# A fused attention and expert block: value products in column groups, two experts in row groups, exponents 1024 wide

**Profile.** One profiled execution on the slowest core, in us unless ns is written; L12 is line 12 of the kernel. 1 busy time (PEld: TensorE's weight loads), 2 busy tenths in 40 slices (PEclk: granted clock), 3 DMA queues, 4 the chain that ended last, 5 costly groups with the idle time before them and its releaser, 6 DMA issues.

```text
span 394.5 us, 6873 instructions
## 1 busy us (share of the span) xinstructions
PE 363.8 (92%) x2523; PEld 155.6 (39%) x2548; DVE 309.0 (78%) x540; ACT 318.7 (81%) x497; POOL 129.7 (33%) x124
## 2 busy tenths in 40 slices
PE   0399799999999999999999999999999999999985
PEld 0243123544334334444443434444434344444443
DVE  4568898999988879899999997999977830263934
ACT  1557746877899999778789999869889988788893
POOL 2354787101026950002200777202312683002000
PEclk9999779999999999999999999999999999999998
DMA  8000352000000000003050000000000000000001
GB/s 291 3 5 0 103 174 58 2 2 3 0 0 2 1 2 0 6 12 109 1 161 36 19 1 28 2 1 28 2 0 2 0 0 2 2 0 2 0 2 54
DMA packets 8400, 10.99 MB, mean 28 GB/s; under 512 B 1528, under 2 KB 5968, under 8 KB 8368
## 3 DMA queue, kind: packets, MB, share of 16 engines
q1 hardware_dynamic: 7920, 10.18, 8.0%
q10 hardware_dynamic: 448, 0.38, 0.3%
HBM read 9.39 MB, written 1.13 MB: 27 GB/s over the span
## 4 chain that ended last, share of the span: by engine, by line
PE 70%; ACT 12%; DVE 9%; issue 4%; DMA 3%; POOL 2%; SPq 0%; DVEq 0%; ACTq 0%; POOLq 0%
PE psum L505 8%; PE psum L602 8%; PE psum L606 7%; PE psum L491 7%; PE psum L604 7%; PE psum L519 6%; ACT L685 5%; PE psum L575 4%; ACT probs L770 4%; PE psum L620 3%; PE psum L632 3%; DVE hid L1100 2%; DVE half_max L1042 2%; PE psum L624 2%; PE psum L639 2%
## 5 line engine op out<-in xcount | busy, mean ns | idle before, releaser
L1042 DVE TENSOR_REDUCE half_max<-psum 128x1 f32<-128x512 f32 x256 | 165.4, 684 | 25.3 <-PE psum L491 24.3
L770 ACT ACTIVATE probs<-psum 128x512 f16<-128x512 f32 x256 | 139.1, 597 | 35.2 <-PE psum L505 27.4
L685 ACT ACT_TABLE_LOAD x60 | 77.0, 1283 | 3.8 <-issue 2.8
L491 PE MATMUL psum<-k_all,q_all 32*128 32x512 f16 x256 | 65.3, 397 | 3.9 <-DVE half_max L1042 3.3
L505 PE MATMUL psum<-q_less,k_all 32*128 32x512 f16 x256 | 60.5, 383 | 2.5 <-ACT probs L770 1.5
L602 PE MATMUL psum<-hid,w_hi 128*128 128x512 f16 x160 | 61.2, 382 | 1.4 <-DVE hid L1100 0.3
L604 PE MATMUL psum<-hid,w_hi 128*128 128x512 f16 x160 | 60.9, 381 | 0.0
L606 PE MATMUL psum<-hid,w_lo 128*128 128x512 f16 x160 | 60.8, 380 | 0.0
L1306 POOL CAST g<-g 128x512 f16<-128x512 f32 x32 | 21.4, 670 | 95.0 <-ACT g L789 89.6
L519 PEld LDWEIGHTS psum<-v_all,probs 128*128 128x128 f16 x1024 | 39.3, 96 | 31.4 <-issue 15.6
L1310 POOL TENSOR_TENSOR g<-g,g 128x512 f16<-128x512 f32 x32 | 43.7, 1367 | 2.2
(11 more groups left out here) (150 smaller groups left out, 475.7 us busy)
## 6 DMA issues: line engine op xcount, KB each, us to landing
mask<-choice_rows SPq DMA_DIRECT2D x32, 128.0 KB, 3.6
route_w<-weight_rows SPq DMA_DIRECT2D x4, 512.0 KB, 3.8
beta<-in_w SPq DMA_DIRECT2D x1, 768.0 KB, 6.5
out<-cur SPq DMA_DIRECT2D x3, 256.0 KB, 2.0
x_tok<-in_x SPq DMA_DIRECT2D x2, 256.0 KB, 4.5
alpha<-in_w SPq DMA_DIRECT2D x1, 512.0 KB, 7.3
w<-in_w SPq DMA_DIRECT2D x1, 384.0 KB, 7.7
w<-in_w ACTq DMA_DIRECT2D x1, 336.0 KB, 4.3
```

The source lines that it names most:

```text
L491: mm(psum[:, MAXB + i, :], q_all[r, u, t * P:(t + 1) * P], k_all[r, u, half * 512:(half + 1) * 512], start=True, stop=True).then_inc(*pe0. ...
L685: nc.scalar.add_instruction(mybir.InstLoadActFuncSet(name=nc.get_next_instruction_name(), act_func_set_id=sets[0], engine=mybir.EngineType ...
L770: nc.scalar.activation(probs[:, slot, i, :], psum[:, XB + i, :], ACT.Exp, scale=HD ** -0.5).then_inc(*act0.one("exp", U, n, i))
L1042: V.tensor_reduce(half_max[:, pr, n // 2, i, n % 2:n % 2 + 1], psum[:, MAXB + i, :], AXX, ALU.max).then_inc(*vec0.one("max", U, n, i))
```

**Starting point.**

| | before |
|---|---|
| time, median of 3 runs | 396.11 us |
| the profiled execution: its own time | 396.46 us |
| its span | 394.5 us |
| TensorE matmul busy (PE) | 363.8 us, 92% |
| VectorE busy (DVE) | 309.0 us, 78% |
| ScalarE busy (ACT) | 318.7 us, 81% |
| of that, 60 table loads | 77.0 us |
| GpSimd busy (POOL) | 129.7 us, 33% |
| chain that ended last, by engine | PE 70%, ACT 12%, DVE 9% |

**Task.**

```python
def _L0_attn_ref(x, w_qkv, b_qkv, w_proj, b_proj):      # x (2, 1024, 128), 8 heads of 16
    q, k, v = (heads(t) for t in jnp.split(x @ w_qkv + b_qkv, 3, axis=-1))
    scores = jnp.einsum('bhqd,bhkd->bhqk', q, k) * scale
    attn = jax.nn.softmax(scores, axis=-1)
    out = jnp.einsum('bhqk,bhkd->bhqd', attn, v)
    return out.transpose(0, 2, 1, 3).reshape(B, S, D) @ w_proj + b_proj
...
# the ffn, 2048 tokens of width 128, E = 8 experts of H = 64 hidden units, K = 2 chosen
logits = _gelu(xf @ w_r1 + b_r1) @ w_r2 + b_r2
top_p, top_i = jax.lax.top_k(jax.nn.softmax(logits, axis=-1), K)
top_p = top_p / jnp.sum(top_p, axis=-1, keepdims=True)
for _ in range(2):
    ctx = jnp.concatenate([integrated, v], axis=-1)
    shared_ctrl = _gelu(ctx @ w_s1 + b_s1) @ w_s2 + b_s2      # 3 * 128 wide: alpha, beta, gate
    x_shared, v_shared = _inl(shared_ctrl, integrated, v, mu)
    hidden = _gelu(jnp.einsum('tc,tch->th', ctx_e, expert_w1[flat_idx]) + b1)
    ctrl = jnp.einsum('th,tho->to', hidden, expert_w2[flat_idx]) + b2
    x_r, v_r = _inl(ctrl, x_e, v_e, mu)                       # then weighted by top_p and summed over K
    x_next = sw * x_shared + (1.0 - sw) * x_r
    v_next = sw * v_shared + (1.0 - sw) * v_r
    halt = sigmoid(_gelu(x_next @ w_h1 + b_h1) @ w_h2 + b_h2)
    refined = _gelu(x_next @ w_f1 + b_f1) @ w_f2 + b_f2
    integrated = integrated + halt * refined * integration_weight
    v = v_next
...
xn = _layernorm(x, axis=-1)
x = x + _L0_attn_ref(xn, ...) + _L0_ffn_ref(xn, ...)
```

**Change tried.** In `attend` the two heads' exponents of a step are one instruction over two banks (128x1024) and not two (128x512). The product with the values is turned round: the values (32 columns, of which 16 are values and the rest ones) are the stationary operand and 512 queries of exponents the moving one, and the four products of a key tile (two halves, two heads) write 32 partitions each of one bank; this is done every second step. VectorE then copies the bank to `weighed`, and four transposes bring it back to queries by columns for the division. The two choices of a token are sorted by expert, so that expert 0 can only be the first and expert 7 only the second; these two share the last tile of the second weights, each in 64 rows, with one masked copy (`hid_ends`), and their products run as pairs on 64 rows each; so does the bias product. The order of the products and the strings of `MERGE` are new for all four engines (the strings are left out here).

```diff
@@ -24,8 +24,12 @@
 PAIRS = 8
 KEYS = 2 * TB
 HG = 4
-VC = HD + 2
+VC = 32
 MC = E * H // P
+
+
+ORDER = (1, 2, 3, 4, 5, 6, 0, 7)
+MB = MC - 1
...
+def some_queries(ap, half):
+
+    return ap.rearrange("p (t h q) -> p h t q", h=2, q=P)[:, half]
+
...
-        mask = sb("mask", [P, 2, MC, 2, CH], BF16)
+        mask = sb("mask", [P, 2, MB, 2, CH], BF16)
+        mask_ends = sb("mask_ends", [P, 2, CH], BF16)
         route_w = sb("route_w", [P, 2, 2, CH], F32)
         g16 = sb("g16", [P, MC, 2, CH], F16)
-        hid = sb("hid", [P, MC, 2, 2, CH], F16)
+        hid = sb("hid", [P, MB, 2, 2, CH], F16)
+        hid_ends = sb("hid_ends", [P, 2, CH], F16)
...
-            def scores(U, n, i):
+            def scores(U, n):
                 u, pr, k, half = U // 2, U % 2, n // 2, n % 2
                 if n == 0:
                     pe.wait_ge(*vec0.at("q_less", U))
                 if U or n:
-                    pe.wait_ge(*act0.at("exp", *before(U, n), i))
-                r = slice(64 * pr + 32 * i, 64 * pr + 32 * i + 32)
-                mm(psum[:, XB + i, :], k_all[r, u, k * P:(k + 1) * P], q_less[r, half * 512:(half + 1) * 512],
-                   start=True, stop=True).then_inc(*pe0.one("scores", U, n, i))
-
-            def weigh(U, n):
-                u, pr, k, half = U // 2, U % 2, n // 2, n % 2
-                pe.wait_ge(*act0.at("exp", U, n, 1))
-                if n == 0:
+                    pe.wait_ge(*act0.at("exp", *before(U, n)))
+                for i in range(2):
+                    r = slice(64 * pr + 32 * i, 64 * pr + 32 * i + 32)
+                    last = mm(psum[:, XB + i, :].rearrange("p (t q) -> p t q", q=P),
+                              k_all[r, u, k * P:(k + 1) * P], some_queries(q_less[r, :], half),
+                              start=True, stop=True)
+                last.then_inc(*pe0.one("scores", U, n))
+
+            def weigh(U, k):
+
+
+                u, pr = U // 2, U % 2
+                pe.wait_ge(*act0.at("exp", U, 2 * k + 1))
+                if k == 0:
                     for c in (u // 2 * 2, u // 2 * 2 + 1):
                         pe.wait_ge(*vec0.at("v", c))
                     if U:
-                        pe.wait_ge(*vec0.at("norm", U - 1))
-                for i in range(2):
-                    for t in range(TB // 2):
-                        at = (i * TB + half * TB // 2 + t) * (HD + 1)
-                        last = mm(psum[:, PVB, at:at + HD + 1],
-                                  probs[:, (U * KEYS + n) % RING, i, t * P:(t + 1) * P],
-                                  v_all[:, u, k, 2 * pr + i, 0:HD + 1],
-                                  start=(n == 0 and i == 0 and t == 0), stop=(k == TB - 1),
-                                  skip_group_check=True)
-                last.then_inc(*pe0.one("weigh", U, n))
+                        pe.wait_ge(*vec0.at("weighed", U - 1))
+                for half in range(2):
+                    for i in range(2):
+                        at = 32 * (2 * half + i)
+                        last = mm(psum[at:at + 32, PVB, :], v_all[:, u, k, 2 * pr + i, :],
+                                  probs[:, (U * KEYS + 2 * k + half) % RING, i, :],
+                                  start=k == 0, stop=k == TB - 1)
+                last.then_inc(*pe0.one("weigh", U, k))
+
+            def weighed_back(U):
+                n = take("weighed", U)
+                pe.wait_ge(*vec0.at("weighed", U))
+                pe.wait_ge(*vec0.at("ident32"))
+                for t in range(TB // 2):
+                    last = nc.tensor.transpose(psum[:, n, t * P:(t + 1) * P],
+                                               weighed[:, t * P:(t + 1) * P], ident32[:])
+                last.then_inc(*pe0.one("weighed", U))
 
             def attend():
                 for U in range(PAIRS):
                     for n in range(KEYS):
-                        for i in range(2):
-                            scores(U, n, i)
-                            yield
-                        if n >= 2:
-                            weigh(U, n - 2)
-                            yield
-                    for n in (KEYS - 2, KEYS - 1):
-                        weigh(U, n)
+                        scores(U, n)
                         yield
+                        if n % 2 and (U or n > 1):
+                            weigh(*((U, n // 2 - 1) if n > 1 else (U - 1, TB - 1)))
+                            yield
+                        if n == 2 and U:
+                            weighed_back(U - 1)
+                            yield
+                weigh(PAIRS - 1, TB - 1)
+                yield
+                weighed_back(PAIRS - 1)
+                yield
...
-                        products = [("beta", j) for j in range(3)]
-                        products += [(kind, j) for j in range(3)
-                                     for kind in (("alpha", "gate") if it else ("gate",))]
-                        for kind, j in products:
-                            n = take(kind, c, it, j)
+                        def own(kind, j):
+
                             o = {"alpha": 0, "beta": 1, "gate": 2}[kind] * D
-                            if j == 0:
-                                if kind == "beta":
-                                    pe.wait_ge(*pool0.at("w_lo", 2))
-                                    pe.wait_ge(*pool0.at("gs_lo", c, it))
-                                mm(psum[:, n, :], w_hi[:, S2 + o:S2 + o + P], g16s[lane][:],
-                                   start=True, stop=False)
-                                yield
-                                mm(psum[:, n, :], w_lo[:, S2 + o:S2 + o + P], g16s[lane][:],
-                                   start=False, stop=True).then_inc(*pe0.one(kind, c, it, j))
-                                yield
-                                continue
-                            for m in range(MC):
+                            n = take(kind, c, it, 1) if j == 1 else banks.of(kind, c, it, 2)
+                            for m in range(MB):
                                 if kind == "beta" and j == 1:
                                     if m == 0:
                                         pe.wait_ge(*pool0.at("w_lo", 4))
                                     pe.wait_ge(*vec0.at("masked", c, it, m))
                                 a = W2 + m * 3 * D + o
                                 hi, lo = (hid[:, m, part, j - 1, :] for part in range(2))
-                                mm(psum[:, n, :], w_hi[:, a:a + P], hi, start=m == 0, stop=False)
+                                mm(psum[:, n, :], w_hi[:, a:a + P], hi, start=j == 1 and m == 0, stop=False)
                                 yield
                                 mm(psum[:, n, :], w_hi[:, a:a + P], lo, start=False, stop=False)
                                 yield
-                                mm(psum[:, n, :], w_lo[:, a:a + P], hi, start=False, stop=False)
-                                if m == MC - 1:
-                                    if kind == "beta" and j == 1:
-                                        pe.wait_ge(part_loaded, 96)
-                                        pe.wait_ge(route_loaded[c // 2], 96)
-                                    mm(psum[:, n, :], b2_part[:, j - 1, o:o + P], route[:, tokens],
-                                       start=False, stop=True).then_inc(*pe0.one(kind, c, it, j))
-                                yield
+                                last = mm(psum[:, n, :], w_lo[:, a:a + P], hi, start=False,
+                                          stop=j == 2 and m == MB - 1)
+                                if j == 2 and m == MB - 1:
+                                    last.then_inc(*pe0.one(kind, c, it, 2))
+                                yield
+
+                        def ends(kind):
+
+
+                            o = {"alpha": 0, "beta": 1, "gate": 2}[kind] * D
+                            a = W2 + MB * 3 * D + o
+                            n = (banks.of(kind, c, it, 1), take(kind, c, it, 2))
+                            if kind == "beta":
+                                pe.wait_ge(*vec0.at("masked", c, it, MB))
+                            half = (slice(0, H), slice(H, P))
+                            for w, part in ((w_hi, 0), (w_hi, 1), (w_lo, 0)):
+                                for s in range(2):
+                                    mm(psum[:, n[s], :], w[half[s], a:a + P], hid_ends[half[s], part, :],
+                                       start=s == 1 and w is w_hi and part == 0, stop=False)
+                                yield
+                            if kind == "beta":
+                                pe.wait_ge(part_loaded, 96)
+                                pe.wait_ge(route_loaded[c // 2], 96)
+                            mm(psum[:, n[0], :], b2_part[half[0], o:o + P], route[half[0], tokens],
+                               start=False, stop=True).then_inc(*pe0.one(kind, c, it, 1))
```

(133 more changed lines are left out.)

71 lines of the change are left out of this document (35 added, 36 removed).

**Forecast.** TensorE was taken to bound the kernel (busy 363.8 of 394.5 us), with ScalarE taking turns as the limit. From 396 us, minus 4 (TensorE net), 7 (exponents) and 2 (new order) gave 383 us, range 367 to 398 us.

**Outcome.** Change in run time: +2.6%.

The changed kernel took 406.39 us (median of 4 runs, 405.6 to 407.38) against 396.01 us before: a ratio of 1.0262, with a 95% interval of 1.0226 to 1.0297. It is slower by about 10 us.

The account below looks back on a forecast made before the run.

Parts of the forecast that it names:

- The new order, "with fewer and larger steps, I put at 2 us" in favour: All engines' order of work: fewer and larger steps were to save 2 us.
- VectorE gains a copy per unit and loses part of a mask: nothing.: VectorE: an added copy per unit against a smaller mask, put at no change in time.
- The value products in column groups: side by side, with a loss of 7 us on TensorE: TensorE's value products: 27 us replaced by 14 us, plus 15 us of shape changes and roughly 5 us of transposes.
- The way in which the time was to end on the slower side: Column products not running side by side: 56 us in place of 14, half showing, about 404 us; slower given 0.14.
- The products of experts 0 and 7 as pairs on 64 rows each, minus 11 us: TensorE's last expert tile: 18 us saved over 20 groups, less 7 us for two shape changes each.
- The exponents of two heads in one instruction, minus 7 us: ScalarE's exponents: 0.12 us less in each of 128 steps, minus 15 us, of which perhaps half counts.
- ScalarE takes turns with TensorE as the limit, so perhaps half of this counts: The reason for counting 7 us of the 15 us that wider exponents were to save on ScalarE.
- the 11 us it put on them: Forecast gain of the new forms: net about 4 us on TensorE and 7 us from ScalarE's exponents.

**Why the prediction was wrong.**

The forecast was 383 us, 13 us faster; the kernel became 10 us slower. The account by the runs, from 396.4 us (the kernel before, as timed beside the first of them), is this:

| | us |
|---|---|
| the sorted choices and VectorE's copies put into the kernel before: 402.3 | +5.9 |
| from there to the same work in the new order: 425.2 | +23.0 |
| the new forms of exponents, values and last expert tile in that order: 406.4 | -18.8 |
| together | +10 |

**The main cause is the new order of the four engines' work.** With nearly the same products, exponents and copies, the kernel took 402.3 us in the old order and 425.2 us in the new one. "Order" is meant as the change made it: the four merge strings and the grouping of the experts' second products, which now go choice by choice for alpha and then for gate, together with the products with the values, which are done every second step. What the traces show of it is that TensorE's weight loads for the maxima wait 46.8 to 48.8 us for VectorE in every run with the new strings as they are, whatever forms the products have, and 29.0 to 30.9 us in those with the old ones, and that the clock falls to half in stretches of mid-kernel where it stood at full speed before, in the clearest of them (172 to 177 us) with no expert product between maxima and scores and with waits of up to 0.75 us. When pairs of maxima alone were moved in TensorE's string, and nothing else, the time rose by another 32 us to 438.8 us. Which of the strings, or whether the grouping, is most to blame was not separated, and evenly spaced maxima on TensorE alone, under the other three strings as they are, are shown not to be the cure. Of the new forms only the wide exponents were also run in the old order, so it is not shown that the new work suits the new order better than the old one.

How much of the 23 us is waiting and how much is the lower clock was not separated either. From the run of 402.3 us to that of 425.2 us TensorE's matmuls are busy for 19.1 us longer (388.9 against 369.8) and idle for 5.5 us longer (35.8 against 30.3, of spans of 424.7 and 400.1), with nearly the same products, and the mean granted clock fell from 0.978 to 0.923. With levels of 1.2 and 2.4 GHz, as the distances of 0.43 and 0.22 us between starts show them, these means stand for about 18 and 65 us at half speed. An estimate from these numbers: had TensorE been the limit in all of it, the lower clock would cost 24 us, as much as the whole difference. That it costs in full is not shown: two executions of the kernel before took 396.4 us each with mean clocks of 0.964 and 0.984.

The steps of the prediction, one by one:

**The new order, "with fewer and larger steps, I put at 2 us" in favour.** This step failed, and with it the sign. It cost 23 us. It was put down as a small gain without any row behind it, although the kernel's engines run in written orders and the change rewrote all four. "Fewer and larger steps" did not shorten the waits: VectorE's maxima and TensorE's weight loads waited longer for each other, and the clock was lower.

**"VectorE gains a copy per unit and loses part of a mask: nothing."** Mis-sized. In the old order the copies, the sorting of the choices and the new arrangement of the experts cost 5.9 us together. That run still had the full mask, which the change makes smaller, so its 5.9 us may be somewhat too much; the kernel after, with the smaller mask, still has VectorE busy for 319.6 us against 309.0.

**The value products in column groups: side by side, with a loss of 7 us on TensorE.** The mechanism held, and the size was misread. Before, the eight value products of a step cost 0.21 us, 27 us over 128 steps. The four products of a key tile start together and cost 0.33 us to the next full product, the change of shape included; four transposes back cost 0.49 us. This part of the timeline after shows both:

```profile
159.92 0.40 PE L540 MATMUL psum<-probs,v_all 128*32 128x512 f16 x4
...
160.25 0.39 PE L620 MATMUL psum<-hid,w_hi 128*128 128x512 f16 x1
...
161.66 0.39 PE L522 MATMUL psum<-q_less,k_all 32*128 32x512 f16 x2
...
161.98 0.66 PE L550 MATMUL psum<-ident,weighed 128*128 128x128 f32 x4
...
162.47 0.38 PE L620 MATMUL psum<-hid,w_hi 128*128 128x512 f16 x1
```

So 64 x 0.33 + 8 x 0.49 = 25 us stand where 27 us stood, and with the values put back the kernel took 406.4 us (404.0 to 411.1), which cannot be told from the time with the change. The loss of 7 us came from the price of a change of array shape, put at 0.23 us: a pair of 32-row scores that took 0.45 us up to the next start, less the 0.22 us of a product. But that pair lasted 0.52 us at 0.38 us for each product, so its second product had started 0.13 us after the first. A pair that starts together takes 0.32 us up to the next start (161.66 to 161.98), and the change costs about 0.10 us. The way in which the time was to end on the slower side, products that do not run side by side, did not happen. The page TensorEngine Tiling (Array Packing) of the Trainium skill (Key Properties) says that a change of tiling mode drains TensorE. The trace agrees: in 53 places the weight loads of the value products stand 16.4 us in sum with nothing to wait for but their own engine. The value products before, which followed a change of shape as well, show 15.6 us in 59 places, so the column groups brought hardly more of it.

**The products of experts 0 and 7 as pairs on 64 rows each, minus 11 us.** The mechanism held, and the gain was rather larger. The sum itself has a slip: two changes of shape at 0.23 us in each of 20 groups are 9 us and not 7. At the 0.10 us that a change costs they are 4. In the kernel after:

```profile
184.66 0.61 PE L641 MATMUL psum<-hid_ends,w_hi 64*128 64x512 f16 x4
...
185.63 0.39 PE L620 MATMUL psum<-hid,w_hi 128*128 128x512 f16 x1
```

Eight products take 185.63 - 184.66 = 0.97 us and would take 8 x 0.22 = 1.76 one after another: 0.8 us for each of 20 groups, 16 us, an estimate from one group. The runs agree by difference: of the 18.8 us that all new forms gave in the new order, splitting the exponents accounts for 3.0 and putting the values back for none that shows, which leaves about 16 for this part, give or take 2, if the parts simply add up. It was not run alone.

**The exponents of two heads in one instruction, minus 7 us.** Mis-sized twice. One 1024-wide instruction takes 1023 ns, not 970 (a figure without a row behind it), so ScalarE saves 8 us and not 15. And the wait that it brings is larger: ScalarE idled 11.8 us longer ahead of its exponents when these alone were made wide in the kernel before, and the time was 3.8 us longer (399.8 us), while in the changed order the wide exponents are 3.0 us to the good (409.4 us without them). "ScalarE takes turns with TensorE as the limit, so perhaps half of this counts" had no row behind it either.

The work that the prediction counted did shrink, and by more than it said: in the new order the new forms gave 18.8 us, against the 11 us it put on them. What it left out is that the saved time is only had if the engines meet at the right moments.

**What to carry to other kernels.**

In a kernel whose engines run in written orders, an order is itself a term of the sum: here it was worth 23 us, more than the 18.8 us of all the new instructions together. Put the old work into the new order (or the new extras into the old one) before you judge a new instruction. Wait totals between two engines at unchanged durations, like 29 against 48 us for the maxima, are the sign to look for; they are not the price, as this total was 48 us at 406.4 us and at 425.2 us alike. When you take the price of a change of array shape from a row, see first that the products in it started together: here 0.13 us of late start made 0.10 us look like 0.23. Widening an instruction over two producers saves its fixed part and adds a wait for the slower of them; whether that pays can change sign with the order around it.

**What the hardware showed.**

- TensorE's clock fell to half without any long pause: between 172.34 and 177.09 us the longest time from one start to the next was 1.15 us, with products on 32 rows and a few on 32 columns. The 32-row products left the clock at full speed in the same stretch before, where full products stood between them. With three full products of 240 columns added ahead of the scores there, the clock fell at 176 us with full products between the maxima as well.
- A ScalarE exponent of 128x1024 took 1023 ns and one of 128x512 took 597: 426 ns for 512 columns more, and 171 ns that do not scale.
- Adding 66 full products of 240 columns in starved stretches did not raise the mean clock (0.94 to 0.945); the dip at 265 to 275 us went away, and the one at 175 us became longer (0.50 from 180 to 185 us, against 1.00 without the added products).
- After two 32-row products that started together the next 128-row product started 0.32 us later, against 0.22 us after a full one: 0.10 us for the change of array shape. Four 128x32 products of 512 columns, side by side, took 0.33 us up to the next full product.
